# Attention and expert kernel on eight cores: new job orders, normalising on GpSimd, and keys of later pairs in one burst

**Profile.** One profiled execution on the slowest core, in us unless ns is written; L12 is line 12 of the kernel. 1 busy time (PEld: TensorE's weight loads), 2 busy tenths in 40 slices (PEclk: granted clock), 3 DMA queues, 4 the chain that ended last, 5 costly groups with the idle time before them and its releaser, 6 DMA issues.

```text
span 331.7 us, 6229 instructions; the slowest of 8 cores (327.9 to 331.7 us)
## 1 busy us (share of the span) xinstructions
PE 269.7 (81%) x2414; PEld 216.1 (65%) x2414; DVE 196.8 (59%) x382; ACT 185.7 (56%) x228; POOL 175.3 (53%) x150
## 2 busy tenths in 40 slices
PE   0959879976499769976998699879878986988992
PEld 0558668965288558854885588558657764765871
DVE  2688844664454746574537664668447774743783
ACT  1684444631648365727574566566656746657850
POOL 1522031810669546845684668367666865783450
PEclk9998987997879998999899899999999999999997
DMA  7989621110120030002000200020000000000000
GB/s 192 262 200 187 157 65 34 32 31 2 16 56 2 0 59 14 2 0 70 2 3 0 73 2 0 2 71 2 0 2 2 0 3 1 3 0 2 2 0 16
DMA packets 17533, 13.00 MB, mean 39 GB/s; under 512 B 10024, under 2 KB 14896, under 8 KB 17504
## 3 DMA queue, kind: packets, MB, share of 16 engines
q1 hardware_dynamic: 17312, 12.54, 16.2%
q10 hardware_dynamic: 192, 0.07, 0.1%
HBM read 12.38 MB, written 0.20 MB: 38 GB/s over the span
## 4 chain that ended last, share of the span: by engine, by line
PE 37%; DVE 31%; issue 13%; ACT 8%; DMA 7%; SPq 4%; DVEq 0%; ACTq 0%
PE CT L586 10%; PE ST L561 8%; DVE mx L1013 5%; PE DB L510 5%; DMA MR<-nm 4%; DVE ST L1043 3%; DVE DB L983 3%; PE ST L566 3%; ACT PR L790 3%; DVE K L1058 3%; SPq L300 3%; PE DB L615 3%; DMA xe<-in_x 3%; DVE acc L1080 2%; DVE mxb L1022 2%
## 5 line engine op out<-in xcount | busy, mean ns | idle before, releaser
L390 POOL TENSOR_TENSOR PL<-PR,PH 128x512 fp32r<-128x512 f32 x120 | 152.6, 1294 | 94.2 <-ACT PH L797 82.8
L790 ACT ACTIVATE PR<-ST 128x1024 f32<-128x1024 f32 x64 | 65.7, 1026 | 91.8 <-DVE ST L1043 51.3
L797 ACT ACTIVATE PH<-PR 128x1024 fp32r<-128x1024 f32 x64 | 67.9, 1061 | 6.6 <-ACT PR L790 0.8
L1013 DVE TENSOR_REDUCE mx<-DB 128x4 f32<-128x1024 f32 x56 | 66.8, 1221 | 5.0 <-PE DB L615 4.0
L586 PE MATMUL CT<-PH,xh 64*128 64x512 f32 x256 | 53.8, 415 | 0.8 <-DVE PL L1100 0.5
L586 PE MATMUL CT<-PL,xh 64*128 64x512 f32 x256 | 51.8, 399 | 0.0
L586 PE MATMUL CT<-PH,xl 64*128 64x512 f32 x256 | 51.4, 396 | 0.0
L561 PE MATMUL ST<-Qh,K 64*128 64x256 f32 x384 | 41.4, 294 | 6.4 <-ACT PR L790 6.4
L561 PEld LDWEIGHTS ST<-Qh,K 64*128 64x128 f32 x384 | 33.3, 194 | 14.8 <-ACT PR L790 12.3
L615 PE MATMUL DB<-K,Qh 64*128 64x512 f32 x80 | 18.6, 465 | 23.3 <-DVE K L1058 12.4
L1043 DVE TENSOR_TENSOR ST<-ST,tab 128x512 f32<-128x512 f32 (+1 forms) x16 | 9.7, 655 | 35.8 <-PE ST L566 35.8
(11 more groups left out here) (151 smaller groups left out, 430.0 us busy)
## 6 DMA issues: line engine op xcount, KB each, us to landing
W<-in_w SPq DMA_DIRECT2D x16, 256.0 KB, 5.9
tab<-bias_by_distance SPq DMA_DIRECT2D x8, 384.0 KB, 4.1
edge<-bias_by_distance SPq DMA_DIRECT2D x16, 90.0 KB, 4.7
xe<-in_x SPq DMA_DIRECT2D x2, 512.0 KB, 7.8
PR<-in_wqT SPq DMA_DIRECT2D x1, 512.0 KB, 6.2
PR<-in_wkT SPq DMA_DIRECT2D x1, 512.0 KB, 7.0
PR<-in_wvT SPq DMA_DIRECT2D x1, 512.0 KB, 4.1
PR<-in_wo SPq DMA_DIRECT2D x1, 512.0 KB, 4.9
```

The costliest lines, as they stand in the source:

```text
L390: nc.gpsimd.tensor_tensor(PL[:, n % RS, :, h, :], PR[:, n % RP, :, h, :], raw(PH[:, n % RS, :, h, :]), ALU.subtract).then_inc(lo_done, 1)
L790: nc.scalar.activation(PR[:, n % RP, :, :, :].rearrange("p i h q -> p h i q"), ST[:, :].rearrange("p (h i q) -> p h i q", i=2, h=2), ACT.E ...
L797: nc.scalar.activation(PH[:, n % RS, :, :, :], PR[:, n % RP, :, :, :], ACT.Copy).then_inc(hi_done, 1)
L1013: nc.vector.reduce_max(mx[:, :, t, 2 * c:2 * c + 2], place_of("max", j, g)[:, :].rearrange("p (h s k) -> p h s k", h=2, s=2), AX).then_inc ...
```

**Starting point.**

- median of 3 runs: 336.37 us (336.19 to 336.69)
- the profiled execution's own time: 333.54 us
- its span on the slowest core (core 2): 331.7 us (all cores 327.9 to 331.7)
- granted TensorE clock of the cores: 0.947 to 0.972
- busy: TensorE, VectorE, ScalarE, GpSimd: 269.7, 196.8, 185.7, 175.3 us
- scores of the first step of the loop end: about 80 us
- TensorE busy in the first 80 us: 61.7 us
- TensorE busy from 120 to 300 us: 153.3 us
- keys of later pairs, 64 rows x 512 columns: 156 matmuls, 391 to 417 ns each, two side by side
- keys of the first pair and a half, 128 rows x 512 columns: 18 matmuls, 395 to 448 ns each

**Task.**

```python
xn = layernorm(x)                                   # x: 2048 x 128
q, k, v = heads(xn @ Wq), heads(xn @ Wk), heads(xn @ Wv)    # 16 heads of 64
scores = einsum("bhqd,bhkd->bhqk", q, k) + rel_bias[bucket(key - query)]
s = merge(softmax(scores) @ v) @ Wo
gates = softmax(top2(xn @ Wr + br)), spread over 8 experts
f = sum_e gates[e] * (relu(xn @ W1[e] + b1[e]) @ W2[e] + b2[e])
out = x + s * silu(f)
```

**Change tried.** Every engine's setup order and the orders of the loads and of the loop's steps are new. The tokens are normalised on GpSimd and not on VectorE, and their statistics are scaled in two halves. The keys of a later pair's half are made in one go of six matmuls over 128 rows, where two phases of six over 64 rows each stood; the first half moves from step 7 to step 6, the second lies wholly in step 1. VectorE makes the low keys of the first half, and the first two maxima, in step 1 and not in step 0; ScalarE saves the second half's keys ahead of step 2's exponential. Both phases of the output stand in one slot. At the end the two tiles of 128 tokens go separately, the first one's last two operations on GpSimd, with a store from another queue each.

```diff
 TENSOR_ORDER = jobs(
-    "xq.0 u.0 a.0 a.1 up.0 u.1 route.0 up.1 q.0 a.2 x.0 a.3 x.1 down.0 q.1 x.2 b.0 k.0 up.2 k.1 x.3 b.1 m.0 k.2 m.1 up.3 "
-    "k.3 down.1 m.2 b.2 m.3 m.4 down.2 b.3 m.5 m.6 gt.0 up.4 bias2.0 m.7 m.8 down.3 m.9 up.5 q.2 m.10 m.11 down.4 m.12 "
-    "up.6 m.13 q.3 m.14 down.5 m.15 k.4 up.7 down.6 k.5 down.7")
+    "u.0 u.1 xq.0 a.0 a.1 up.0 q.0 route.0 up.1 a.2 x.0 x.1 a.3 down.0 q.1 x.2 b.0 k.0 up.2 k.1 x.3 b.1 m.0 k.2 m.1 "
+    "up.3 k.3 down.1 m.2 m.3 b.2 b.3 m.4 m.5 down.2 gt.0 up.4 m.6 up.5 bias2.0 m.7 m.8 m.9 down.3 m.10 q.2 m.11 "
+    "down.4 m.12 up.6 q.3 m.13 m.14 down.5 k.4 m.15 up.7 k.5 down.6 down.7")
...
 POOL_ORDER = jobs(
-    "k.0 w_low.0 k.1 w_low.1 v.0 w_low.2 w_low.3 w_low.4 w_low.5 w_low.6 marks.0 xh_low.0 w_low.7 xh_low.1 xh_low.2 "
-    "xh_low.3")
+    "w_low.0 k.0 norm.0 norm.1 k.1 w_low.1 norm.2 norm.3 v.0 w_low.2 w_low.3 w_low.4 xh_low.0 w_low.5 xh_low.1 "
+    "marks.0 w_low.6 xh_low.2 w_low.7 xh_low.3")
 LOAD_ORDER = jobs(
-    "x_own.0 q.0 diffs.0 k.0 w1.0 x.0 router.0 router_bias.0 x.1 w1.1 b1.0 w2.0 w1.2 w2.1 store.0 v.0 o.0 w1.3 far.0 "
-    "tables.0 w1.4 tables.1 b2.0 w2.2 w2.3 w1.5 w1.6 tables.2 w2.4 w1.7 w2.5 w2.6 row.0 w2.7")
+    "x_own.0 diffs.0 q.0 w1.0 x.0 w1.1 k.0 x.1 b1.0 w1.2 b2.0 v.0 w2.0 far.0 w1.3 router.0 router_bias.0 w2.1 o.0 "
+    "w1.4 store.0 w1.5 w1.6 w2.2 tables.0 w2.3 tables.1 w2.4 w1.7 tables.2 w2.5 w2.6 w2.7 row.0")
 TENSOR_STEPS = [[jobs(slot) for slot in step.split("|")] for step in (
-    "max.0||max.1", "keys_first.1|keys_second.1|", "max.2||max.3", "max.4||", "out_first.0|out_second.0|max.5", "max.6||max.7",
-    "||", "keys_first.0|keys_second.0|")]
+    "max.0||max.1", "|keys_first.1|", "||max.2 max.3", "||", "max.4 out_first.0 out_second.0|max.5|", "max.6||max.7", "|keys_first.0|", "||")]
 SCALAR_STEPS = [jobs(step) for step in (
-    "exp.0 high.0", "exp.0 high.0", "exp.0 k_high.1 ctx.0 high.0", "exp.0 high.0", "exp.0 high.0", "exp.0 high.0", "exp.0 high.0",
-    "exp.0 high.0")]
+    "exp.0 high.0", "exp.0 high.0", "k_high.1 exp.0 ctx.0 high.0", "exp.0 high.0", "exp.0 high.0", "exp.0 high.0", "exp.0 high.0", "exp.0 high.0")]
 VECTOR_STEPS = [jobs(step) for step in (
-    "near.0 k_low.0 max.0 max.1", "near.0", "near.0 k_low.1 max.2 ctx.0", "max.3 max.4", "heads.0 heads.1 max.5", "max.6 max.7", "combine.0", "")]
+    "near.0", "k_low.0 max.0 near.0 max.1", "near.0 k_low.1 ctx.0 max.2", "max.3", "max.4 heads.0 heads.1 max.5", "max.6 max.7", "combine.0", "")]
...
+                def normalise(c):
+                    pool.wait_ge(scale_ready, c // 2 + 1)
+                    nc.gpsimd.memset(xe[:, c * TC:(c + 1) * TC, 0:1], 1.0).then_inc(xe_ready, 1)
+                    for t in range(c * TC, (c + 1) * TC):
+                        nc.gpsimd.tensor_scalar(xe[:, t, 1:], xe[:, t, 1:], mv[:, t, 0:1], rs[:, t:t + 1], ALU.subtract,
+                                                ALU.mult).then_inc(xe_ready, 1)
...
-                def keys(half, g, second):
+                def keys(half, g):
                     pair = g + 2 - half
...
-                    for k, (wk, xs) in enumerate(((WKTh, xTh), (WKTh, xTl), (WKTl, xTh))):
-                        for r in range(2):
-                            c = r ^ second
-                            cs = slice((2 * half + c) * CH, (2 * half + c + 1) * CH)
-                            last = nc.tensor.matmul(place[:, c * CH:(c + 1) * CH], wk[lane(r), pair, :], xs[lane(r), cs],
-                                                    start=k == 0 and not second, stop=k == 2 and second == 1, skip_group_check=True)
-                            if k == 2:
-                                last.then_inc((keys_ready if second else keys_half)[r], 1)
+                    place = free_place("keys_first", half, g)
+                    for c in range(2):
+                        cs = slice((2 * half + c) * CH, (2 * half + c + 1) * CH)
+                        split_product(place[:, c * CH:(c + 1) * CH], (WKTh[:, pair, :], WKTl[:, pair, :]), (xTh[:, cs], xTl[:, cs])
+                                      ).then_inc(keys_ready[c], 1)
...
-                save_ctx(NPAIR - 1)
+                for t in range(QT):
+                    dve.wait_ge(ctx_lower, NPAIR + t)
...
+                    nc.vector.tensor_tensor(tile_of(ctx_s[:, :], t), tile_of(CT[:, CH:2 * CH], t), tile_of(ctx_s[:, :], t), ALU.add).then_inc(ctx_saved, 1)
```

More of the change, by code:

```diff
@@ L33 @@
 KEY_ORDER = [0, 1, STEPS - 1, *range(2, STEPS - 1)]
-NEAR_STEPS = 3
+NEAR_STEPS = [KEY_ORDER.index(block) for block in (0, 1, STEPS - 1)]
+OWN, NEXT, PREV = NEAR_STEPS
 CH = 512
@@ L82 @@
 TENSOR_ORDER = jobs(
[3 rows of a table removed]
[3 rows of a table added]
 SCALAR_ORDER = jobs(
-    "own.0 xq.0 w.0 u.0 a.0 a.1 w.1 hidden.0 u.1 stats.1 exp.0 hidden.1 q.0 padded.0 a.2 x.0 w.2 a.3 w.3 x.1 q.1 x.2 b.0 k.0 k.1 x.3 "
-    "hidden.2 b.1 k.2 hidden.3 k.3 w.4 w.5 b.2 b.3 gt.0 hidden.4 w.6 xh.0 hidden.5 q.2 xh.1 w.7 xh.2 hidden.6 q.3 "
-    "k.4 hidden.7 k.5 xh.3")
[3 rows of a table added]
 VECTOR_ORDER = jobs(
[4 rows of a table removed]
[4 rows of a table added]
 POOL_ORDER = jobs(
-    "k.0 w_low.0 k.1 w_low.1 v.0 w_low.2 w_low.3 w_low.4 w_low.5 w_low.6 marks.0 xh_low.0 w_low.7 xh_low.1 xh_low.2 "
-    "xh_low.3")
+    "w_low.0 k.0 norm.0 norm.1 k.1 w_low.1 norm.2 norm.3 v.0 w_low.2 w_low.3 w_low.4 xh_low.0 w_low.5 xh_low.1 "
+    "marks.0 w_low.6 xh_low.2 w_low.7 xh_low.3")
 LOAD_ORDER = jobs(
-    "x_own.0 q.0 diffs.0 k.0 w1.0 x.0 router.0 router_bias.0 x.1 w1.1 b1.0 w2.0 w1.2 w2.1 store.0 v.0 o.0 w1.3 far.0 "
-    "tables.0 w1.4 tables.1 b2.0 w2.2 w2.3 w1.5 w1.6 tables.2 w2.4 w1.7 w2.5 w2.6 row.0 w2.7")
+    "x_own.0 diffs.0 q.0 w1.0 x.0 w1.1 k.0 x.1 b1.0 w1.2 b2.0 v.0 w2.0 far.0 w1.3 router.0 router_bias.0 w2.1 o.0 "
+    "w1.4 store.0 w1.5 w1.6 w2.2 tables.0 w2.3 tables.1 w2.4 w1.7 tables.2 w2.5 w2.6 w2.7 row.0")
 TENSOR_STEPS = [[jobs(slot) for slot in step.split("|")] for step in (
-    "max.0||max.1", "keys_first.1|keys_second.1|", "max.2||max.3", "max.4||", "out_first.0|out_second.0|max.5", "max.6||max.7",
-    "||", "keys_first.0|keys_second.0|")]
+    "max.0||max.1", "|keys_first.1|", "||max.2 max.3", "||", "max.4 out_first.0 out_second.0|max.5|", "max.6||max.7", "|keys_first.0|", "||")]
 SCALAR_STEPS = [jobs(step) for step in (
-    "exp.0 high.0", "exp.0 high.0", "exp.0 k_high.1 ctx.0 high.0", "exp.0 high.0", "exp.0 high.0", "exp.0 high.0", "exp.0 high.0",
-    "exp.0 high.0")]
+    "exp.0 high.0", "exp.0 high.0", "k_high.1 exp.0 ctx.0 high.0", "exp.0 high.0", "exp.0 high.0", "exp.0 high.0", "exp.0 high.0", "exp.0 high.0")]
 FIRST_OF_STEP = [jobs(step) for step in ("k_high.0", "", "", "", "", "", "", "")]
 VECTOR_STEPS = [jobs(step) for step in (
-    "near.0 k_low.0 max.0 max.1", "near.0", "near.0 k_low.1 max.2 ctx.0", "max.3 max.4", "heads.0 heads.1 max.5", "max.6 max.7", "combine.0", "")]
+    "near.0", "k_low.0 max.0 near.0 max.1", "near.0 k_low.1 ctx.0 max.2", "max.3", "max.4 heads.0 heads.1 max.5", "max.6 max.7", "combine.0", "")]
 SHARES = [job for job in TENSOR_ORDER if job[0] in ("down", "bias2")]
@@ L117, in exists @@
 def exists(kind, i, g):
-    if kind in ("keys_first", "keys_second", "k_high", "k_low"):
+    if kind in ("keys_first", "k_high", "k_low"):
         return g + 2 - i < NPAIR
@@ L232, in build @@
         m_ready = s_("m_ready")
-        sm_ready, st_ready, pv_done, keys_half, keys_ready, o_half, o_ready = (
-            [s_(f"{n}{r}") for r in range(2)] for n in ("sm_ready", "st_ready", "pv_done", "keys_half", "keys_ready", "o_half", "o_ready"))
-        ctx_lower, ctx_saved, o_read, res_ready = (s_(n) for n in ("ctx_lower", "ctx_saved", "o_read", "res_ready"))
+        sm_ready, st_ready, pv_done, keys_ready, o_half, o_ready = (
+            [s_(f"{n}{r}") for r in range(2)] for n in ("sm_ready", "st_ready", "pv_done", "keys_ready", "o_half", "o_ready"))
+        ctx_lower, ctx_saved, o_read, acc_ready = (s_(n) for n in ("ctx_lower", "ctx_saved", "o_read", "acc_ready"))
+        res_ready = [s_(f"res_ready{t}") for t in range(QT)]
         place_of = lambda *job: DB[TWO_BANK_JOBS.index(job) % 2]
         out_place = lambda g: place_of("out_first", 0, g + 1) if g + 1 < NPAIR else DB[len(TWO_BANK_JOBS) % 2]
+        tile_of = lambda ap, t: ap.rearrange("p (h q) -> p h q", h=2)[:, :, t * P:(t + 1) * P]
         def wait_both(engine, pair, count):
@@ L323, in _ @@
                     if g + TR < NPAIR:
-                        sp.wait_ge(near_done, (g + 1) * NEAR_STEPS)
+                        sp.wait_ge(near_done, (g + 1) * len(NEAR_STEPS))
                         load_tables(g + TR)
                     load_row(g + 1)
-                sp.wait_ge(res_ready, 1)
-                sp.dma_start(out.rearrange("(t p) d -> p t d", p=P), y[:, :, :]).then_inc(out_done, 16)
-                sp.wait_ge(out_done, 16)
+                sp.wait_ge(res_ready[0], 1)
+                sp.dma_start(out[0:P, :], y[:, 0, :]).then_inc(out_done, 16)
```

(76 more changed lines are left out.)

**Forecast.** The prediction took TensorE as the busiest engine, stalled between head pairs by VectorE's queue. From 336.4 us it took 19 for the loop, 3 for the setup and 1 for the tail: about 313 us, range 304 to 326.

**After the run.** Faster: a run takes 8.4% less time than it did.

| | before | after |
|---|---|---|
| median of 10 runs | 336.53 us | 308.53 us |
| ratio of after to before | | 0.9162 (0.9139 to 0.9185) |
| the profiled execution's own time | 333.54 us | 306.82 us |
| its span on the slowest core | 331.7 us (core 2) | 305.0 us (core 6) |
| granted TensorE clock of the cores | 0.947 to 0.972 | 0.955 to 0.995 |

The last three rows are read from the timelines of all eight cores, with ScalarE's exponentials (line 790 before, 798 after) as marks, and add up to the mean span. In some runs the cores of one die had a lower clock and the time was longer (325.7 and 328.2 us after, 348.95 us before); the ratio leaves these out. The kernel is 28 us faster, and the loop of the pairs has 26.2 of the 26.6 us by which the mean span fell. The setup did not get shorter.

A forecast was written before the change was run, and what follows sets the result against it.

The forecast's parts named there:

- the loop's term: Head-pair loop: 4 us a pair; six full boundaries and a weaker one would give 27 us, of which 19 were counted.
- the setup's 3 us: Setup: normalising, 3.4 us on VectorE's chain, starts some microseconds earlier on GpSimd with statistics in halves, gaining 3 us.
- The idle time at the change of pairs, 4.2 us in 30.6: Head-pair loop: TensorE waits 3.5 us for low keys, 0.4 for a maximum, 0.3 for an exponential.
- The wait of the second maximum for the low keys' bank: Head-pair loop after the change: a new wait of about 0.9 us, counted in the forecast.
- The cause is VectorE's queue: Loop, step 0: low keys (1.22 us) and two maxima with bias additions (about 3.8 us) delay step 1's bias.
- the saving of the keys ahead of the exponential: Loop, step 2: the second half's keys are saved ahead of the exponential; no size of its own given.
- The earlier burst lets the keys be saved ahead: Loop: making keys earlier in one burst permits saving the second half's keys ahead of step 2's exponential.
- The burst itself has as many passes, so TensorE's work is unchanged: Key burst in the loop: as many 512-column passes as before, so no change in TensorE's work.
- The clock's share: Loop: idle TensorE then works slower, scores 0.63 us instead of 0.40; included in the 4 us a pair.
- The tail's 1 us: Tail: last products (1.17 us) and about 3.2 us of VectorE after them overlap by tiles, gaining 1 us.
- The strongest case for a slower kernel, 342 us: Key conversions and GpSimd's normalising stall TensorE, 1 us a step boundary, 5 us of setup; no pair-boundary gain; slower 0.06.

**Why the time came out as forecast, and which steps did not.**

The forecast was 313 us, the measurement 308.5, ratio 0.9162 (0.9139 to 0.9185). The direction, the place and the order of size were right, several steps were not. That the time came within 5 us is in part luck: the loop's term was 7 us too small, the setup's 3 us too large, and the 5 us that the new key burst costs stood nowhere in the sum.

**The main cause** of the 28 us is the order of jobs at step 2 of each head pair, where ScalarE now writes the high parts of the next pair's keys ahead of the step's exponential. Before, exponential, high keys, low keys (VectorE) and the maximum that needs their bank ran in a row, and TensorE waited up to 2.57 us for it before the next scores. With only this exchange undone in the new kernel it took 331.5 us, about 23 us more; with only this exchange made in the old kernel it took 321.6 us, 14.4 us less. The exchange also takes away what the clock lost behind the wait: looking at pairs 1 to 5 on the eight cores, it fell in steps 2 and 3 in 12 of these 40 pairs of the old kernel, in none with the exchange, and in 20 of 40 pairs of the new kernel with it undone. The rest needs the other orders with it: moving VectorE's low keys and maxima out of step 0 alone gave 1.7 us, all the new orders of the loop together 29.4 us (306.2 us).

**"The idle time at the change of pairs, 4.2 us in 30.6" was right.** The new kernel waits 0.9 us in a pair. The wait of the second maximum for the low keys' bank, which the prediction called new, is there with 0.7 us where 0.9 was counted. It is not new, though: the old kernel has it at the same place (core 2), and it was 0.9 of the 3.5 us.
```profile
176.75 0.50 PE L615 MATMUL DB<-K,Qh 64*128 64x512 f32 x2 [0.90 <-DVE K L1058]
```

**"The cause is VectorE's queue" was wrong in its weight.** The prediction put VectorE's queue of step 0 first and named the saving of the keys ahead of the exponential second. By the runs it is the other way round. Moving the queue alone cut step 0 from 5.29 to 3.25 us at once, but step 1 grew from 2.81 to 4.28 us and step 2 from 5.15 to 5.50. The prediction followed VectorE, and TensorE set step 1: its keys waited for the first maximum's bank as before (3.01 us behind step 0's exponential), and 2.9 us of its own keys and values stood behind them, so step 2's scores came 0.5 us earlier and not 2. The clock, which fell behind step 2's wait in 29 of 40 pairs and not in 12, took most of that. In the run with all the loop's orders, where the keys stand one slot later, steps 0 and 1 take 6.9 us together and not 7.5; that the slot does this was not tried by itself. The 3.5 us of a pair's waits were labelled with the low keys, which VectorE makes at both places, and the longer of the two waits was the one at step 2.

**"The earlier burst lets the keys be saved ahead" was wrong.** The exchange needs no burst: the 321.6 us run has it with the keys in two phases at their old places.

**"The burst itself has as many passes, so TensorE's work is unchanged" failed.** The passes are as many, but the burst costs 0.41 us. With the loop's new orders and keys in two phases over 64 rows the old kernel took 306.2 us, with the burst over 128 rows 311.2 us; thirteen bursts, 5.4 us in the loop. At each change of the row form two matmuls start 0.32 to 0.34 us behind the last one and not 0.23; inside the burst it is 0.23 as elsewhere. The Trainium skill, in "TensorEngine Tiling (Array Packing)", Key Properties, says that a change of the tiling mode, not only of the tile, drains TensorE; the trace agrees, at 0.2 us a change. The keys stand between scores and values over 64 rows, so a burst pays it twice.

**The term of the loop, 19 us, was too small.** The same queues, followed by durations, had given 4 us a pair and 27 us; 8 were taken off for friction between the queues. Measured: 3.5 us a pair, 26.2 us in the loop, with the burst's 5 us already paid out of it. That burst is the largest friction that the runs show. From step 0's scores to step 3's the new kernel takes 11.7 us where the prediction followed 10.5, and the old one 14.9 (means over pairs and cores).

**The clock's share was right in kind.** The prediction read 0.63 us for scores after the wait, where 0.40 is usual. Over 187.3 to 190.5 us the granted clock of the old kernel was 0.55, mostly the lower of its two levels, 1.2 GHz, behind 2.57 us of standing still:
```profile
187.30:190.50 3.20, 3.13 (x22) 2.74 (x24) 3.17 (x6) 0.70 (x1) 2.36 (x2) 0.55 0.08 20
```
(stretch, length, then busy time of TensorE, its weight loads, VectorE, ScalarE, GpSimd, then clock, DMA share, GB/s). With the exchange undone in the new kernel the pairs in which the clock fell spent 8.75 us in steps 2 and 3 on one core, the others 7.27, so a fall costs 1.5 us there; in the old kernel it cost 0.9 us (9.17 and 8.23 us, means). It does not fall behind every wait, which is why equal pairs differ. In the new kernel the same steps ran at 1.00:
```profile
170.00:173.00 3.00, 2.96 (x34) 2.22 (x30) 1.48 (x2) 2.15 (x3) 2.56 (x2) 1.00 0.06 5
```
The Trainium skill says in "TensorE: Matmul & The Clock Gate", Part 1, that the array's clock goes to half when the engine has been idle and back when it has been busy; the trace agrees.

**The setup's 3 us did not come.** The setup took 80.5 us before and 80.7 after. The prediction read VectorE's normalising on the chain and took its move to GpSimd as a gain, as it would start earlier. It does start earlier, at 17.8 and not 20.3 us (means of the cores), but GpSimd is slower at it: four tiles take 3.2 us there, 0.81 us each, and in the old kernel VectorE's median for one was 0.34 us. The 3.4 us that the prediction read were four tiles at 0.85 us, made while GpSimd worked on the weights' low parts. These are GpSimd's rows of the new kernel (core 6):
```profile
27.52 3.24 POOL L364 TENSOR_SCALAR xe<-xe,mv,rs 128x127 f32<-128x127 f32 x4
...
30.79 3.23 POOL L364 TENSOR_SCALAR xe<-xe,mv,rs 128x127 f32<-128x127 f32 x4
...
36.10 2.53 POOL L369 TENSOR_TENSOR W1S<-W,W1S 128x512 fp32r<-128x512 f32 x2
```
The last tile is done at 34.0 us here and at 33.4 us in the mean of the cores, where VectorE was done at 31.2, and the weights' low parts wait behind. Besides, the router's weights now came behind large loads, and TensorE stood 6.2 us for them. With that load and the first bias tables moved forward the kernel took 306.3 us, and TensorE stood 7.7 us for GpSimd's low parts. That GpSimd's normalising is what holds the setup then is read from this trace; normalising back on VectorE with the new orders was not tried.

**The tail's 1 us was right.** From the start of the last exponential to the end every core took 13.5 us before and 12.5 after. The last pair's steps ahead of it lost 0.4 us, so 0.6 us is left in the table's last row. The new loop and burst with the old setup and tail took 311.2 us, 0.9263 of the old kernel against 0.9162: about 3 us for setup and tail together, of which the tail and the last pair have 1.2 and the loop 1.7.

**The strongest case for a slower kernel, 342 us,** had a new bank wait replace the old wait whole, and the key conversions stall TensorE anew. The bank wait was there before (0.9 us, now 0.7), the 2.6 us wait went with nothing in its place, and the conversion ahead of the exponential is what took it away. On the setup it was in part right: GpSimd's normalising does hold the weights' low parts up, and the gain there was lost, though the setup did not grow.

**What to carry to other kernels.**

When a wait carries the name of a job that an engine does at two places, look up both places and take the one with the longest wait; only one order of two names stood there, and it was worth 14 us alone and 23 us in company. When a job is moved out of one engine's queue, follow the other engines through the same step: here TensorE had a wait of its own and 2.9 us of work between the two scores, and left 0.5 of 2.0 us. An equal number of matmul columns is not equal time if the row form changes between neighbours: count the changes.

**What the runs showed of the hardware.**

- A change between matmuls over 64 and over 128 rows costs TensorE 0.2 us at full clock, seen as two starts 0.09 to 0.11 us later than the usual 0.23 us; 26 of them were 5.4 us of the loop.
- The same wait of TensorE is followed by a fall of the clock in some pairs and not in others: 2.2 to 2.6 us of standing still at step 2, and a fall in 12 of 40 pairs of the old kernel and 29 of 40 where only VectorE's jobs were moved.
- VectorE's small additions and comparisons with two inputs in SBUF grow when GpSimd works. Fifteen comparisons took 1.25 us before (35.5 to 36.8 us), while GpSimd was idle. In the new kernel, beside two GpSimd operations of 1.27 us each (36.10 to 38.63 us), they took 3.42 us:
```profile
25.31 1.15 DVE L941 TENSOR_TENSOR ex<-lg,m 128x16 f32<-128x16 f32 x1
...
36.17 3.42 DVE L950 TENSOR_TENSOR cmp<-lg 128x16 f32<-128x16 f32 x15
```
The longest of them took 1.28 us, the median 0.16 us; on each of the eight cores one took 1.23 us or more, and none over 0.19 us in the old kernel. The subtraction at 25.31 took 0.17 us before, and here began while GpSimd's 1.27 us operation ran (25.16 to 26.43) and ended with it, at 26.46. "GPSIMD Engine Reference" of the Trainium skill, Specifications, says that GpSimd's SBUF interfaces are shared with VectorE, with contention for VectorE's instructions with two SBUF inputs; the trace agrees, and it looks as if the small one waits until the large one is through. No run isolates this.
